# Fused attention and block-quantized feed-forward: another order of turns and weighings in the attention phase, and two exponent steps on another engine

**Profile.** One profiled execution on the slowest core, in us unless ns is written; L12 is line 12 of the kernel. 1 busy time (PEld: TensorE's weight loads), 2 busy tenths in 40 slices (PEclk: granted clock), 3 DMA queues, 4 the chain that ended last, 5 costly groups with the idle time before them and its releaser, 6 DMA issues. The chain is left out here.

```text
span 788.8 us, 22751 instructions
## 1 busy us (share of the span) xinstructions
PE 718.7 (91%) x8759; PEld 496.6 (63%) x8800; DVE 628.0 (80%) x1425; ACT 533.9 (68%) x886; POOL 444.3 (56%) x456
## 2 busy tenths in 40 slices
PE   1899999999899988989838999999999999999996
PEld 1788888888888877878813444444444444444443
DVE  2566888888978899798685888888888888888886
ACT  2354656657666675666576777777777777777775
POOL 6276777777867778777752444444444444444442
PEclk9899999979989997999858999999999999999999
DMA  5122223321323320221000000000000000000001
GB/s 176 42 81 81 91 91 96 96 67 59 95 69 96 96 88 23 69 69 56 2 0 1 15 27 23 18 29 27 25 18 28 27 27 15 28 28 28 14 28 41
DMA packets 20987, 39.27 MB, mean 50 GB/s; under 512 B 2320, under 2 KB 2448, under 8 KB 20880
## 3 DMA queue, kind: packets, MB, share of 16 engines
q1 hardware_dynamic: 20880, 37.82, 14.8%
HBM read 29.43 MB, written 8.39 MB: 48 GB/s over the span
## 5 line engine op out<-in xcount | busy, mean ns | idle before, releaser
L957 POOL TENSOR_TENSOR fz<-inter,finv 128x512 fp8e4<-128x512 f32 x128 | 151.6, 1185 | 213.6 <-DVE finv L1006 213.6
L939 ACT ACTIVATE fzb<-fz 128x512 bf16<-128x512 fp8e4 x128 | 144.2, 1126 | 0.0
L428 PE MATMUL o_ps<-vals,pT 128*128 128x33 f32 x1024 | 132.0, 286 | 2.9 <-issue 2.8
L428 PEld LDWEIGHTS o_ps<-vals,pT 128*128 128x128 f32 x1024 | 128.5, 204 | 7.6 <-issue 3.9
L971 DVE TENSOR_TENSOR inter<-sg,u_ps 128x512 f32<-128x512 f32 x128 | 88.0, 688 | 56.3 <-ACT sg L926 50.3
L895 PE MATMUL g_ps<-gateT,hT 128*128 128x512 bf16 x497 | 130.0, 381 | 2.3 <-PEq L165 1.3
L913 PE MATMUL y_ps<-downT,iT 128*128 128x512 bf16 x499 | 130.9, 382 | 0.8 <-issue 0.2
L895 PE MATMUL u_ps<-upT,hT 128*128 128x512 bf16 x499 | 130.1, 380 | 0.7
L946 ACT ACTIVATE iT<-t_ps 128x512 bf16<-128x512 bf16 x128 | 76.4, 597 | 77.9 <-PE t_ps L903 77.9
L686 DVE TENSOR_REDUCE nmax<-s_ps 128x8 f32<-128x1024 f32 x64 | 75.3, 1218 | 28.3 <-PE s_ps L381 28.3
L646 POOL TENSOR_TENSOR wy<-wM,wy 128x512 f32<-128x512 bf16 x48 | 54.6, 1166 | 73.0 <-DVE wM L806 73.0
(11 more groups left out here) (89 smaller groups left out, 1222.3 us busy)
## 6 DMA issues: line engine op xcount, KB each, us to landing
x<-x_dram SPq DMA_DIRECT2D x32, 256.0 KB, 2.7
ctx<-ctx_dram SPq DMA_DIRECT2D x32, 256.0 KB, 2.9
out_dram<-y SPq DMA_DIRECT2D x32, 256.0 KB, 2.0
wraw<-w_gate_dram SPq DMA_DIRECT2D x16, 256.0 KB, 3.4
wraw<-w_up_dram SPq DMA_DIRECT2D x16, 256.0 KB, 3.7
wraw<-w_down_dram SPq DMA_DIRECT2D x16, 256.0 KB, 4.4
ident<-identity_dram SPq DMA_DIRECT2D x1, 64.0 KB, 1.9
```

The source lines that it names most:

```text
L428: mm = nc.tensor.matmul(outputs[:, head // HO, head % HO, :], pT[:, (n * 2 + half) % HALVES, r, g, :], vals[:, u, head, :], start=True, st ...
L939: nc.scalar.activation(blocks_last(zb[:, s, :]), z8[:, c % 3, :].rearrange("p (b j) -> p j b", b=NB), ACT.Copy).then_inc(zb_ready, 1)
L957: nc.gpsimd.tensor_tensor(z8[:, c % 3, :].rearrange("p (b j) -> p b j", b=NB), inter[:, s, :].rearrange("p (b j) -> p b j", b=NB), inv[:, ...
```

**Starting point.**

| what | value |
|---|---|
| median of 3 runs | 786.43 us (786.24 to 787.48) |
| the profiled execution: its own time, its span | 790.77 us, 788.8 us |
| busy over the span: TensorE, VectorE, ScalarE, GpSimd | 718.7, 628.0, 533.9, 444.3 us |
| stretch 60 to 340 us: TensorE, VectorE, ScalarE, GpSimd busy | 260.92, 239.03, 176.64, 209.43 of 280 us |
| stretch 60 to 340 us: granted TensorE clock | 0.91 |
| stretch 400 to 788 us (feed-forward): granted TensorE clock | 0.97 |
| one exponential (L508), one copy of turned activations (L533) | 1.02 us, 0.60 us |
| one copy of the values (L495) | 0.63 us |
| `winv` (L784), `wfac` (L787) on VectorE, mean of one | 0.65 us, 0.31 us |

**Reference program.**

```python
def _mha(q, k, v):                       # 16 heads of 32, causal
    scores = einsum('bhqd,bhkd->bhqk', qh, kh) / sqrt(hd)
    scores = where(causal, scores, -10000.0)
    return merge(einsum('bhqk,bhkd->bhqd', softmax(scores), vh))

def _mx_linear(x, w):                    # blocks of 32, shared power-of-two scale
    return einsum('bsh,oh->bso', _q_act(x), _q_w(w))

x = x + _mha(layernorm(x), ctx, ctx)     # x, ctx: 32 x 128 x 512, f32
h = layernorm(x)
gate, up = _mx_linear(h, w_gate), _mx_linear(h, w_up)   # 512 -> 2048
x = x + _mx_linear(silu(gate) * up, w_down)             # 2048 -> 512
```

**Modification.** On TensorE the three turns of weights stand in one step, behind the scores, behind the first half of the weighing and behind the turned scores; the one for the first matrix stood at the end of the step before. The turn of the activations comes right behind the subtraction of the maxima, and the second half of the weighing behind it. ScalarE's copies follow the new order, and its copy of the values moves from ahead of the maxima's copy to the end of its step. Of the weights' three exponent steps two (`winv` and `wfac`) move from VectorE to GpSimd.

```diff
--- before.py
+++ after.py
@@ -93,7 +93,7 @@
 W_ROUND = 7
 W_BACK2 = 8
 W_CLAMP = 8
-W_TURN0 = 8
+W_TURN0 = 9
 W_TURN1 = 9
 W_TURN2 = 9
 HALVES = 3
@@ -452,10 +452,10 @@
                                              hq[:, n % 2, k * P:(k + 1) * P], identb[:, :])
                 mm.then_inc(th_ready, 1)
 
-            steps([(SCORE, scores), at(W_TURN1, turn_weights, 1), (TURN_Q, turn_q), at(WEIGH, weigh, 0),
-                   at(W_TURN2, turn_weights, 2), (TURN_K, turn_k), (SCORE, turned_scores),
-                   (SCORE, turn_maxima), (SCORE, mask_turned), (SCORE, subtract_maxima),
-                   at(WEIGH, weigh, 1), at(W_TURN0, turn_weights, 0), (TURN_H, turn_hidden)])
+            steps([(SCORE, scores), at(W_TURN0, turn_weights, 0), (TURN_Q, turn_q), at(WEIGH, weigh, 0),
+                   at(W_TURN1, turn_weights, 1), (TURN_K, turn_k), (SCORE, turned_scores),
+                   at(W_TURN2, turn_weights, 2), (SCORE, turn_maxima), (SCORE, mask_turned),
+                   (SCORE, subtract_maxima), (TURN_H, turn_hidden), at(WEIGH, weigh, 1)])
 
         @block.scalar
         def _(act):
@@ -544,10 +544,10 @@
                 nc.scalar.activation(to, turnw.rearrange("p (k c) -> p k c", k=NK),
                                      ACT.Copy).then_inc(tw_free, 1)
 
-            steps([(HIDDEN, hidden), at(W_TURN1, copy_weights, 1), (TURN_Q, copy_q),
-                   (NORMALISE, normalise), at(W_TURN2, copy_weights, 2), (TURN_K, copy_k),
-                   (WIDEN_H, widen), (COPY_VALS, copy_values), (SCORE, copy_maxima), (SCORE, exponentials),
-                   at(W_TURN0, copy_weights, 0), (TURN_H, copy_hidden)])
+            steps([(HIDDEN, hidden), at(W_TURN0, copy_weights, 0), (TURN_Q, copy_q),
+                   (NORMALISE, normalise), at(W_TURN1, copy_weights, 1), (TURN_K, copy_k),
+                   (WIDEN_H, widen), (SCORE, copy_maxima), at(W_TURN2, copy_weights, 2),
+                   (SCORE, exponentials), (TURN_H, copy_hidden), (COPY_VALS, copy_values)])
 
         @block.gpsimd
         def _(pool):
@@ -626,6 +626,18 @@
                                         inv[:, u, :].bitcast(F32).unsqueeze(2).to_broadcast(
                                             [P, NB, BLOCK]), ALU.mult, saturate=False).then_inc(z_ready, 1)
 
+            def weight_factors(n):
+                if n % 2:
+                    return
+                i = n // 2
+                wait(pool, wy_ready, i * KINDS)
+                pool.wait_ge(ws_steps, i * 4 + 2)
+                nc.gpsimd.tensor_scalar(winv[:, :], wpow[:, :], -1.0, INV_BITS, ALU.mult, ALU.add
+                                        ).then_inc(ws_steps, 1)
+                wait(pool, wq_ready, i - 1)
+                nc.gpsimd.tensor_scalar(wfac[:, i % 2, :], wpow[:, :].bitcast(F32), 16.0, None, ALU.mult
+                                        ).then_inc(ws_steps, 1)
+
             def normalise_weights(n, kind):
                 if n % 2:
                     return
@@ -655,6 +667,7 @@
                                         ALU.subtract).then_inc(wback_steps, 1)
 
             steps([(OUT, add_attention), at(W_BACK2, round_weights_back, 2), (ROUND_H, round_hidden),
+                   (W_FACTORS, weight_factors),
                    at(W_NORM, normalise_weights, 0), at(W_NORM, normalise_weights, 1),
                    at(W_NORM, normalise_weights, 2), (INV_ROOT2, inverse_root2),
                    at(W_ROUND, round_weights, 0), at(W_ROUND, round_weights, 1),
@@ -767,25 +780,20 @@
                     return
                 i = n // 2
                 dve.wait_ge(w_in, (i + 1) * 16 * KINDS)
+                wait(dve, ws_steps, i * 4)
                 nc.vector.tensor_reduce(wamax[:, :],
                                         wraw[:, :, :].rearrange("p k (b j) -> p (k b) j", j=BLOCK),
                                         AX, ALU.max, apply_absolute_value=True
                                         ).then_inc(ws_steps, 1)
 
-            def weight_factors(n):
-                if n % 2:
-                    return
-                i = n // 2
-                wait(dve, wy_ready, i * KINDS)
+            def weight_exponents(n):
+                if n % 2:
+                    return
+                i = n // 2
+                wait(dve, ws_steps, i * 4)
                 dve.wait_ge(ws_steps, i * 4 + 1)
                 nc.vector.tensor_scalar(wpow[:, :], wamax[:, :].bitcast(I32), EXP_FIELD, None,
                                         ALU.bitwise_and).then_inc(ws_steps, 1)
-                dve.wait_ge(ws_steps, i * 4 + 2)
-                nc.vector.tensor_scalar(winv[:, :], wpow[:, :], -1.0, INV_BITS, ALU.mult, ALU.add
-                                        ).then_inc(ws_steps, 1)
-                wait(dve, wq_ready, i - 1)
-                nc.vector.tensor_scalar(wfac[:, i % 2, :], wpow[:, :].bitcast(F32), 16.0, None, ALU.mult
-                                        ).then_inc(ws_steps, 1)
 
             def element_powers(n):
                 if n % 2:
@@ -826,7 +834,7 @@
 
             steps([(OUT, reciprocals), (OUT, weigh_outputs), 
                    (SHIFT2, shifts2), (SCORE, maxima), (SCORE, limit_maxima),
-                   (W_MAXIMA, weight_maxima), (W_FACTORS, weight_factors), (W_CLAMP, clamp_weights), (W_CLAMP, scale_weights),
+                   (W_MAXIMA, weight_maxima), (W_FACTORS, weight_exponents), (W_CLAMP, clamp_weights), (W_CLAMP, scale_weights),
                    (OUT, statistics2), (STATS, statistics), (OUT, mean_and_variance2),
                    (STATS, mean_and_variance), (HIDDEN, hidden_maxima), (SCALE_H, clamp_hidden),
                    (HIDDEN, hidden_powers), (SCALE_H, scale_hidden), (HIDDEN, hidden_factors),
```

**After the run.** The kernel now needs 4.6% more time.

The kernel became slower: 824.24 us median (817.74 to 833.70) against 786.34 us, a ratio of 1.0465 with a 95% interval of 1.0367 to 1.0564. Executions of the changed kernel spread by 2%, with granted clocks from 0.909 to 0.929; the ratio leaves out the slowest.

What follows compares the result with a forecast made beforehand. The prediction took TensorE to bound the attention phase: filled gaps would give 1.5 us a pair, some 24 us over 16 pairs; late loads left 0.6 a pair, about 10 us off, so 776 us, range 759 to 797.

Steps and rivals of the forecast that it cites:

- The copy late and the loads late: ScalarE's copy of the values ends about 3.3 us after the subtraction; the last weight load reaches VectorE 2.8 us late each pair.
- The balance: Attention phase: VectorE passes most of the late loads' delay to TensorE, leaving 0.6 us a pair, about 10 us off.
- The forecast's own other side: Late load closes a loop through VectorE, turned scores, exponentials and SyncE, 0.8 us longer than the old pair: about 799 us; slower 0.32.
- The gross gain of 1.5 us a pair, 24 us: Other matrix work fills TensorE's three attention-phase gaps, 20.9 us in 14 pairs: 1.5 us a pair, some 24 over 16.
- The three idle spots of TensorE: TensorE waits, 60 to 380 us: weights' turn for scaled weights 5.9 us, activations' turn for shared-bank copy 8.6, subtraction for maxima 6.4.
- Two exponent steps off VectorE, 0.96 us a pair: VectorE loses two steps a pair, 0.65 and 0.31 us, which GpSimd, 75% busy, can take.

**Why the prediction was wrong.**

The prediction was 776 us (759 to 797), faster than before; the kernel took 824.24 us.

**The main cause.** The kernel became slower because ScalarE's copy of the values went to the end of its step. SyncE issues its loads in order. It waits for that copy before it loads the next context, and the three weight loads stand behind that wait, although they need nothing of it. The last of them left 5.3 us after the subtraction's end where it had left 1.0 us ahead of it, VectorE waited 28.2 us for them in 13 pairs, its weighed outputs came late, and TensorE waited 37.1 us for those before its first weighing half (23.9 us with the copy put back). With the copy alone put back the changed kernel took 784.43 us in place of 824.24; with the copy left at the end and the weight loads issued ahead of the context load it took 785.62 us; with the copy alone moved in the kernel before, four runs took 803.77 to 824.83 us, where that kernel took 792.56 at most. The two former remove VectorE's wait for the loads, the last has it (30.2 us).

**The copy late and the loads late: right, in size too.** The prediction put the end of the values' copy 3.3 us after the subtraction's, and the weights 2.8 us too late for VectorE. In the trace the copy ends 3.0 us after it, and VectorE waits 2.2 us a pair, 3.5 at most.

**The balance: wrong.** The step that failed is the one that let 0.6 us a pair of the gain survive the late loads, about 10 us. It set the gain at 1.5 us a pair and the late loads at 0.9. They cost 2.6 us a pair: 25.24 us with the copy late, 22.66 us with it put back, which over 16 pairs is about the 40 us between 824.24 and 784.43 us. Against the kernel before, a pair lost 2.26 us from the third on (1.6 us of waiting, the rest longer work). The forecast's own other side, a loop that ends in the loads again and makes the pair longer by 0.8 us (799 us), is what happened; its size fell short. The prediction gives no working for the 0.8 us. In the trace part of that loop ran at the lower clock: 0.50 over the 5 us behind a wait of 4 us, and a matmul of the turned scores, which lie between the weighing and the next loads, took 342 ns on average against 302. How much of the loop's length the clock makes up was not tested.

**The gross gain of 1.5 us a pair, 24 us: wrong by itself.** The three idle spots of TensorE, 20.9 us between 60 and 380 us, all but vanished in the changed kernel. With the loads in time, though (the copy put back), a wait of 23.9 us stood before the weighing instead, and TensorE's idle time was 2.1 us a pair against 1.7 before: a pair took 22.66 us against 22.98, and the kernel 784.43 us against 787.91, a ratio of 0.9976 that its interval (0.9943 to 1.0008) does not tell from 1. The error was to read TensorE's idle time as time that filling would give back. VectorE was busy 274.3 of 320 us in the kernel before, in one order, and TensorE must wait for its weighed outputs wherever the other work stands. Taking 0.80 us a pair from VectorE (half of the weights' maxima left out) lowered the time from 784.43 to 780.36 us, 4 us of the 13 that 16 pairs would make (7 us by the ratios to the kernel before, 0.9976 and 0.9892, whose intervals overlap a little), and VectorE then waited 7.8 us for GpSimd's rounding. The traces show the weighing starting 0.10 us behind VectorE's weighed outputs, and that run shows VectorE waiting for GpSimd in turn; which link of that chain sets the pace is open.

The Trainium skill, "Perfetto Trace Analysis", section "Optimization Strategy", says to look at the gaps of the engine under study and at the semaphore that each waits on, and that the same gap in every round, on the engine that should be saturated, can mean too few buffers for the next tile. Here a change of issue order alone, with the same buffers, took VectorE's repeated gap from 28.2 us to none and TensorE's before the weighing from 37.1 to 25.1 us.

**Two exponent steps off VectorE, 0.96 us a pair: wrong.** With the new turns, the copy in its old place and all three steps on VectorE the kernel took 785.22 us, with two of them on GpSimd 784.43 us. VectorE's instructions that then fell beside GpSimd's grew: the activations' exponent step from 169 to 575 ns, the weights' clamp from 549 to 970 ns, while the scaling shrank from 1686 to 959 ns. The Trainium skill, "SBUF — State Buffer", section "Who interferes with whom", says that VectorE and GpSimd share a pair of ports: against an instruction of VectorE that uses this pair, as some forms of `tensor_scalar` do, whichever engine issues first holds it for the whole instruction and the other waits. These lengths agree with it: with two steps on GpSimd, one run of the activations' exponent step took 1.05 us beside GpSimd's multiplication of the weights, and the next 0.17 us while GpSimd stood idle.

**What to carry to other kernels.**

Before a buffer's last reader is moved later, follow the queue that refills the buffer: every load that stands behind that wait moves too, wanted or not, and loads that do not need the wait belong ahead of it (40 us here, for one entry in a list). Do not count idle time on the busiest engine as a gain before asking whether the engines that feed it have slack: here VectorE was 86% busy in a fixed order, and the filled gaps came back, most of them as one wait, at the next place where the two meet. A small step given to GpSimd was not free for VectorE here: price it by all of VectorE's lines, not by the step's own.

**What the runs showed of the hardware.**

A reduction of 128 x 48 maxima over 32 elements took 1.74 us and over 16 elements 0.94 us, 54% of the time for half of the elements. A 128 x 48 scaling, though, took anything from 0.17 to 1.09 us on VectorE in the kernel before, and a 128 x 16 one 1.05 us and, 7 us later, 0.17 us in the kernel with the copy put back. Its timeline, start and duration in us, shows what GpSimd (POOL) ran at both times:

```profile
206.39 3.17 POOL L647 TENSOR_TENSOR wy<-wraw,winv 128x512 f32<-128x512 f32 x3
...
208.54 1.05 DVE L754 TENSOR_SCALAR powr<-amax 128x16 int32<-128x16 int32 x1
...
213.64 1.05 POOL L624 TENSOR_TENSOR z<-h,inv 128x512 fp8e4<-128x512 f32 x1
...
215.93 0.17 DVE L754 TENSOR_SCALAR powr<-amax 128x16 int32<-128x16 int32 x1
```

The long one ended as GpSimd's three multiplications did; the short one came 1.2 us after GpSimd's last instruction, while it stood idle. In these traces the length of a small VectorE instruction said more about what GpSimd ran beside it than about its operands.
